# Cross-attention layer on 8 cores: load order, first-chunk projection and first score pairs moved

## The chip, the cores and the metric

The program runs on the 8 cores of one Trainium2 chip. Each core computes one half of the queries (256 of 512) of one of four batch entries; the cores exchange nothing. The metric is the device time in microseconds (us) of the slowest core. On each core TensorE does the matrix products, VectorE and ScalarE move and split data, GpSimd takes some of the elementwise work, and SyncE issues nearly all DMA.

## The reference

```python
def _lora_linear(x, W, A, B):
    return x @ W + SCALING * (x @ A @ B)          # SCALING = 2, rank R = 16
q = _lora_linear(hidden_states, Wq, Aq, Bq).reshape(bsz, q_len, NH, HD)   # (4, 512, 1024), 32 heads of 32
k = _lora_linear(traces, Wk, Ak, Bk).reshape(bsz, t_len, NKV, HD)         # traces (4, 1601, 1024), 8 key/value heads
v = _lora_linear(traces, Wv, Av, Bv).reshape(bsz, t_len, NKV, HD)
# heads to the front, k and v repeated 4 times over their group
scores = jnp.einsum('bhqd,bhtd->bhqt', q, k) / jnp.sqrt(HD)
attn = jax.nn.softmax(scores, axis=-1)
context = jnp.einsum('bhqt,bhtd->bhqd', attn, v)      # back to (4, 512, 1024)
out = _lora_linear(context, Wo, Ao, Bo)
return hidden_states + out
```

## The kernel before

All products run in float32r on operands split into a high and a low part: ScalarE writes the rounded copy (the high part), VectorE or GpSimd subtracts it from the original (the low part), and TensorE adds high x high, high x low and low x high (`TERMS`). Everything below stands in one program per engine, written out by hand; each engine runs its list in order, and semaphores make it wait for the others. SyncE's list holds the DMAs, and a wait in it holds up all loads behind it.

**Query projection.** The contraction over 1024 features runs in `KT` = 8 slices. Slice k of x and of Wq is loaded (`x_raw`, `wq_raw`, four raw slots), split (`x_parts`, `wq_parts`, three slots, in the trace under the name chunk), and multiplied: 24 products of 128x256 into four PSUM banks. The rank-16 part goes beside it: `a_products` gives x A in `xa_bank`, `copy_xa` (ScalarE) and `low_xa` (VectorE) split it, and eight products with `lora_b` close each bank (`q_ready`). The queries are split by `copy_queries` and `low_queries`, and spilled to DRAM (`q_scr`).

**Folding LoRA into the key and value weights.** `fold_product(k)` forms A B of the key and value LoRA for slice k in one of two banks; `fold(k)` on VectorE adds it to the loaded weights `wkv_raw` (`wkv_summed`), which frees the bank two products later; ScalarE and VectorE then split the slice (`split_wkv`, high and low). So fold product k waits until fold k - 2 is added.

**Keys and values.** The transposed context comes in five chunks of 3, 2, 2, 3 and 3 tiles of 128 positions. Each chunk is loaded per slice (`load_ctx`, which waits until the same slice of the chunk before has been split), split by `split_ctx`, and multiplied to keys (two halves of 128 features, `keys_of`) and values (one tile at a time, `values_of`). Of the first chunk GpSimd subtracts the first five slices (`CTX_ON_POOL` = 5), VectorE the rest.

**Attention.** For each key/value head n the keys and queries are stacked by DMA (`k_stack`, `q_stack`: high, high, low in 96 rows), since one product then gives all three terms. First scores go in pairs of 402 columns (`first_scores`), VectorE takes the maximum of a pair (`read_pair`), and PSUM lets TensorE be two pairs ahead. Then second scores, exponentials, context and denominators follow, 13 key tiles for each of 8 heads. The first 23 pairs of head 0 and 1 are mixed into the last products of the last two chunks: `LATE_STEPS` are 8 steps of the last keys and 40 of values, and `late_pairs` spreads the pairs over them from step `NO_PAIRS` = 4 on. Head 0's `k_stack` can be loaded only when the first half of all keys is split (`FIRST_KEYS`). Of the output weights the first three slices (`WO_EARLY`) are loaded and split before the attention; VectorE splits the third one before its first `read_pair`.

The line numbers below are those of the profile.

## Time and profile before

| | |
|---|---|
| time, median of 3 runs | 337.02 us (336.36 to 339.29) |
| the profiled execution | 337.54 us, span of its slowest core 335.8 us |
| spans of the 8 cores | 332.1 to 335.8 us |
| TensorE, VectorE, ScalarE, GpSimd busy | 93%, 64%, 58%, 38% of the span |
| query projection, folds | up to about 40 us |
| keys and values of all chunks | about 40 to 128 us, mixed with the first pairs from 100 us |
| attention and output | from about 125 us |

The profile comes from one execution; its rows are of the slowest core (core 0) unless another is named. A busy share is a mean over stages with different limits, so the stage at hand is read in rows of its own: which engine stands still before an instruction, and what released it. In the rows PE is TensorE, DVE VectorE, ACT ScalarE, POOL GpSimd and SPq SyncE's DMA queue. An entry "[1.78 <-DVE chunk L634]" says that the engine stood 1.78 us before the instruction, until VectorE's instruction of line 634. The length of a run of matmuls contains the drain of its last one, some 0.16 us.

### The profile page before, as it was taken

The page shows a single profiled execution, that of the slowest core. Times are in us where ns is not written, and L with a number is a line of the kernel's source. Part 1 is how long each engine was busy: PE and PEld are TensorE (multiplying, and loading weights), DVE is VectorE, ACT ScalarE, POOL GpSimd, SP SyncE. Part 2 cuts the span into 40 slices and gives each one's busy share as a digit, 9 for nine tenths or more (in the row PEclk, how much of TensorE's full clock was granted, in tenths as well). Part 3 has the DMA queues.
Part 4 walks back from the last instruction along what each step waited for, and adds up shares of the span by engine and source line. Part 5 has one row for each costly group of instructions (what it writes and reads, how often), then busy time and mean ns, then how long its engine had stood idle before and what let it go on. Part 6 is the DMA issues. An engine that isn't in the chain of part 4 may idle for free.

```text
span 335.8 us, 6048 instructions; the slowest of 8 cores (332.1 to 335.8 us)
## 1 busy us (share of the span) xinstructions
PE 311.4 (93%) x2404; PEld 234.0 (70%) x2404; DVE 214.5 (64%) x287; ACT 193.2 (58%) x368; POOL 126.9 (38%) x92
## 2 busy tenths in 40 slices
PE   3799989999979999999999999999999999899995
PEld 3789979999979986666566555655555655566674
DVE  2479891433839997775867868868867964620053
ACT  3375762442821147775766766867847857955620
POOL 2000520110500114466365365554545744725510
PEclk9899979999999999999999999999999999999999
DMA  6997979995083000791981962954985807925833
GB/s 168 250 331 227 247 219 235 268 268 153 0 210 76 0 2 0 133 208 34 187 187 31 174 169 47 191 136 85 166 245 98 156 0 135 203 104 100 152 128 125
DMA packets 22636, 49.08 MB, mean 146 GB/s; under 512 B 2768, under 2 KB 12496, under 8 KB 22608
## 3 DMA queue, kind: packets, MB, share of 16 engines
q1 hardware_dynamic: 18000, 31.92, 34.6%
q0 software_dynamic: 4608, 16.78, 26.8%
q8 instruction: 19, 0.31, 0.4%
q14 instruction: 9, 0.07, 0.1%
HBM read 23.82 MB, written 3.15 MB: 80 GB/s over the span
## 4 chain that ended last, share of the span: by engine, by line
PE 70%; DVE 12%; DMA 9%; ACT 3%; POOL 2%; issue 1%; SPq 1%; ACTq 0%; POOLq 0%
PE bank L956 14%; PE first L929 13%; PE bank L942 13%; PE first L989 7%; DVE part_max L703 6%; PE bank L970 5%; DMA wq_raw<-in_wq 5%; PE bank L851 4%; PE bank L841 4%; PE first L851 3%; PE bank L853 2%; POOL chunk L426 2%; DMA k_stack<-keys 2%; PE first L841 2%; DMA ctx_raw<-in_ctxT 2%; DVE attn_parts L742 2%
## 5 line engine op out<-in xcount | busy, mean ns | idle before, releaser
L584 ACT ACTIVATE probs<-bank 128x512 f32<-128x512 f32 (+1 forms) x208 | 113.3, 597 | 40.3 <-PE bank L942 37.6
L703 DVE TENSOR_REDUCE part_max<-first 128x1 f32<-128x804 f32 x128 | 121.7, 981 | 22.9 <-PE first L929 21.7
L929 PE MATMUL first<-k_stack,q_stack 96*128 96x402 f32 x256 | 69.2, 359 | 9.7 <-DVE part_max L703 7.2
L942 PE MATMUL bank<-q_stack,k_stack 128*128 128x512 f32 (+1 forms) x208 | 74.9, 418 | 1.4 <-ACT probs L584 1.4
L452 POOL TENSOR_TENSOR run_sum<-probs 128x1024 f32<-128x1024 f32 x24 | 58.8, 2448 | 42.7 <-ACT probs L584 24.1
L929 PEld LDWEIGHTS first<-k_stack,q_stack 96*128 96x128 f32 x256 | 44.1, 189 | 27.1 <-DVE part_max L703 16.2
L942 PEld LDWEIGHTS bank<-q_stack,k_stack 128*128 128x128 f32 (+1 forms) x208 | 37.0, 185 | 20.9 <-issue 10.3
L956 PE MATMUL bank<-probs,values 128*32 128x256 f32 (+1 forms) x832 | 51.5, 383 | 0.0
L450 POOL DMA_DIRECT2D run_sum<-probs x32 | 27.8, 870 | 46.3 <-DMA run_sum<-probs 24.0
L956 PEld LDWEIGHTS bank<-probs,values 128*32 128x32 f32 (+1 forms) x832 | 23.7, 109 | 22.2 <-ACT probs L584 8.1
L811 PE MATMUL first<-x_parts,chunk 128*128 128x256 f32 x192 | 28.6, 311 | 7.6 <-ACT chunk L472 5.1
L419 POOL TENSOR_TENSOR values<-v_parts 128x256 f32<-128x256 f32 (+1 forms) x13 | 9.6, 736 | 63.9 <-ACT v_parts L524 63.9
L811 PEld LDWEIGHTS first<-x_parts,chunk 128*128 128x128 f32 x192 | 27.5, 217 | 8.6 <-DVE x_parts L639 4.5
L841 PE MATMUL bank<-chunk,wkv 128*128 128x384 f32 (+2 forms) x168 | 28.5, 326 | 1.6 <-POOL chunk L426 1.6
L841 PEld LDWEIGHTS bank<-chunk,wkv 128*128 128x128 f32 x168 | 27.1, 198 | 2.5 <-DVE wkv L684 1.9
L673 DVE TENSOR_TENSOR chunk<-ctx_raw,chunk 128x256 fp32r<-128x256 f32 (+2 forms) x35 | 15.9, 518 | 19.7 <-ACT chunk L503 19.7
L851 PE MATMUL bank<-wkv,chunk 128*128 128x512 f32 (+1 forms) x64 | 23.6, 396 | 0.0
L452 POOL TENSOR_TENSOR run_sum<-run_sum,probs 128x1024 f32<-128x1024 f32 x8 | 19.9, 2483 | 1.1
L426 POOL TENSOR_TENSOR chunk<-ctx_raw,chunk 128x384 fp32r<-128x384 f32 x5 | 6.7, 1369 | 35.1 <-ACT chunk L503 35.1
L742 DVE TENSOR_TENSOR attn_parts<-attn,attn_parts 128x256 fp32r<-128x256 f32 x8 | 13.8, 1727 | 9.0 <-ACT attn_parts L597 9.0
L727 DVE STREAM_TRANSPOSE attn<-context 128x256 f32<-128x256 f32 x8 | 3.6, 445 | 24.4 <-ACT context L593 24.4
L853 PE MATMUL bank<-wkv,chunk 128*128 128x256 f32 (+1 forms) x64 | 17.9, 280 | 0.0
(83 smaller groups left out, 335.5 us busy)
## 6 DMA issues: line engine op xcount, KB each, us to landing
run_sum<-probs POOLq DMA_DIRECT2D x32, 512.0 KB, 5.4
k_stack<-keys SPq DMA_DIRECT2D x24, 201.0 KB, 4.1
wq_raw<-in_wq SPq DMA_DIRECT2D x7, 512.0 KB, 9.3
ctx_raw<-in_ctxT SPq DMA_DIRECT2D x16, 192.0 KB, 6.7
q_stack<-q_scr SPq DMA_DIRECT2D x24, 128.0 KB, 3.5
wo_raw<-in_wo SPq DMA_DIRECT2D x5, 512.0 KB, 5.4
wq_raw<-in_wkv SPq DMA_DIRECT2D x8, 256.0 KB, 4.0
ctx_raw<-in_ctxT SPq DMA_DIRECT2D x16, 128.0 KB, 4.0
```

The source lines that it names most:

```text
L450: nc.gpsimd.dma_start(run_sum[:, j, :], probs[:, tile, :], accum_op=ALU.add).then_inc(moved[j], 16)
L452: nc.gpsimd.tensor_tensor(run_sum[:, j, :], probs[:, run[0], :] if i == 1 else run_sum[:, j, :], probs[:, tile, :], ALU.add).then_inc(adde ...
L584: nc.scalar.activation(probs[0:rows, t, h * BANK:(h + 1) * BANK], second[j % NSB][0:rows, :], ACT.Exp, scale=SCALE).then_inc(exp_done, 1)
L703: nc.vector.tensor_reduce(part_max[:, u, half:half + 1], first[:, 2 * half:2 * half + 2, 0:CH], AX.XY, ALU.max).then_inc(first_read, 1)
L811: last = nc.tensor.matmul(q_bank[m // 2][:, m % 2 * QN:(m % 2 + 1) * QN], wq_parts[:, k % WQ_PARTS, wp, m * P:(m + 1) * P], x_parts[:, k, ...
L841: last = nc.tensor.matmul(bank[K_BANKS[c][m]][:, 0:n], wkv[:, k, wp, m * P:(m + 1) * P], x[:, xp, k, 0:n], start=k == 0 and i == 0, stop=k ...
L851: nc.tensor.matmul(target[0:rows, :], x[:, 0, k, t0:t0 + rows], wkv[:, k, :, KV:2 * KV], start=k == 0, stop=k == KT - 1)
L853: last = nc.tensor.matmul(target[0:rows, 0:KV], x[:, 1, k, t0:t0 + rows], wkv[:, k, 0, KV:2 * KV], start=False, stop=k == KT - 1, skip_gro ...
L929: last = nc.tensor.matmul(first[:, c, 0:CH], q_stack[n % NS][0:S3, u * P:(u + 1) * P], k_stack[n % NS][0:S3, c * CH:(c + 1) * CH], start=T ...
L942: nc.tensor.matmul(second[j % NSB][0:rows_of(kt), :], k_stack[n % NS][:, kt * P:kt * P + rows_of(kt)], q_stack[n % NS][:, h * BANK:(h + 1) ...
L956: last = nc.tensor.matmul(context_ps[h * HD:(h + 1) * HD, :], values[0:rows, n, kt, :], probs[0:rows, t, h * QN:(h + 1) * QN], start=t == ...
L989: nc.tensor.matmul(o_bank[u], attn_parts[:, k, xp, qt * P:(qt + 1) * P], wo_parts[k][:, wp, nn * BANK:(nn + 1) * BANK], start=k == 0 and i ...
```

## The change

The LoRA loads of the query projection move from behind the third Wq slice to behind the seventh, the fold loads from behind the fourth to behind the eighth, and their splits with them. The first chunk's context loads alternate with those of the key and value weights. The spill of the queries, the output's LoRA, the query stacks and the first two Wo slices are loaded later, the third Wo slice behind head 0's key stack. On TensorE only four folds stand before the first chunk, the other four within it; its keys and values are computed slice by slice, with the values three slices behind. All eight slices of the first chunk are subtracted on GpSimd. ScalarE and VectorE make the copies of x A before all folds, and the splits of the queries behind the third split of wkv. The first pair of scores comes behind all eight steps of the last keys.

```diff
-FOLDS_BEFORE = {(6, 0): (0, 1), (6, 4): (2,), (7, None): (3,), (7, 0): (4,), (7, 4): (5,), (KT, 0): (6,)}
-CTX_ON_POOL = 5
-CTX_BEHIND = {3: (0,), 4: (1,), 5: (2, 3), 6: (4, 5), 7: (6, 7)}
-XA_AFTER = 3
+LORA_AT, FOLD_AT = 6, KT - 1
+FOLDS_BEFORE = {(7, 2): (0,), (7, 6): (1,), (KT, 0): (2,)}
+FOLDS_AHEAD = 4
+CTX_ON_POOL = KT
+QUERIES_AFTER = 2
+VALUES_BEHIND = 3
...
-NO_PAIRS = 4
+NO_PAIRS = KT
...
             for k in range(KT):
                 sp.wait_ge(wq_lo, wq_split(KT - WQ_RAW + k // 2))
                 sp.dma_start(wkv_raw[:, k, :], wkv_in[k * P:(k + 1) * P, :]).then_inc(wkv_loaded[k], 16)
-            for c in (0, 1):
+                load_ctx(0, k)
+            for c in (1, 2):
                 for k in range(KT):
                     load_ctx(c, k)
...
+            for k in range(KT):
+                load_ctx(LATE, k)
+            load_lora(ao, bo)
             sp.wait_ge(q_stored, KT // 2 * 16)
             sp.wait_ge(wkv_lo, KT)
             for n in range(NS):
                 stack_queries(n)
             for k in range(KT):
-                load_ctx(LATE, k)
-            for k in range(KT):
                 load_ctx(NC - 1, k)
+            for j in range(2):
+                load_wo(j)
+            sp.wait_ge(k_lo, FIRST_KEYS)
+            stack_keys(0)
             for j in range(2, WO_EARLY):
                 load_wo(j)
-            sp.wait_ge(k_lo, FIRST_KEYS)
-            for n in range(NS):
+            for n in range(1, NS):
                 stack_keys(n)
...
+            low_xa(0, xa_bank)
             fold(0)
             for k in range(KT):
                 if k + 1 < KT:
                     fold(k + 1)
-                if k == XA_AFTER:
-                    low_xa(0, xa_bank)
                 split_wkv(k)
-            for k in range(CTX_ON_POOL, KT):
-                split_ctx(0, k)
-            low_queries()
+                if k == QUERIES_AFTER:
+                    low_queries()
...
-            fold_product(KT - 1)
+            fold_product(FOLDS_AHEAD - 1)
...
-            for c in range(LATE):
+            for k in range(KT + VALUES_BEHIND):
+                if k < KT:
+                    for m in range(MK):
+                        keys_of(0, m, k)
+                if k + FOLDS_AHEAD < KT:
+                    fold_product(k + FOLDS_AHEAD)
+                if k >= VALUES_BEHIND:
+                    for i in range(ENDS[0]):
+                        values_of(i, k - VALUES_BEHIND)
+            for c in range(1, LATE):
                 for m in range(MK):
                     for k in range(KT):
                         keys_of(c, m, k)
```

TensorE, from the end of the query projection on, before (first is the four banks of the queries, bank<-fold_b a fold product, bank<-chunk,wkv keys of the first chunk):

```order
L821 MATMUL bank<-x_parts,lora_a 96x256 x16
L831 MATMUL bank<-fold_b,fold_a 128x512
L811 MATMUL first<-x_parts,chunk 128x256 x12
L831 MATMUL bank<-fold_b,fold_a 128x512
L811 MATMUL first<-x_parts,chunk 128x256 x12
L831 MATMUL bank<-fold_b,fold_a 128x512
L879 MATMUL first<-lora_xa,lora_b 128x256 x8
L831 MATMUL bank<-fold_b,fold_a 128x512
L841 MATMUL bank<-chunk,wkv 128x384 x48
```

The same place after the change:

```order
L875 MATMUL first<-lora_xa,lora_b 128x256 x8
L827 MATMUL bank<-fold_b,fold_a 128x512
L837 MATMUL bank<-chunk,wkv 128x384 x6
L827 MATMUL bank<-fold_b,fold_a 128x512
L837 MATMUL bank<-chunk,wkv 128x384 x6
L827 MATMUL bank<-fold_b,fold_a 128x512
L837 MATMUL bank<-chunk,wkv 128x384 x6
L827 MATMUL bank<-fold_b,fold_a 128x512
L837 MATMUL bank<-chunk,wkv 128x384 x6
L827 MATMUL bank<-fold_b,fold_a 128x512
L847 MATMUL first<-wkv,chunk 128x512
```

The 48 products of keys, in a row before, now come in steps of six, and fold products 4 to 7 stand between them.

VectorE at the same place, before (wq_raw<-bank adds a fold, wkv<-wq_raw is a split, lora_xa the low part of x A):

```order
L679 SCALAR_TENSOR_TENSOR wq_raw<-bank,wq_raw 128x512
L666 SCALAR_TENSOR_TENSOR lora_xa<-bank,lora_xa 32x256
L684 TENSOR_TENSOR wkv<-wq_raw,wkv 128x512
L679 SCALAR_TENSOR_TENSOR wq_raw<-bank,wq_raw 128x512
L684 TENSOR_TENSOR wkv<-wq_raw,wkv 128x512
L679 SCALAR_TENSOR_TENSOR wq_raw<-bank,wq_raw 128x512
L684 TENSOR_TENSOR wkv<-wq_raw,wkv 128x512
L679 SCALAR_TENSOR_TENSOR wq_raw<-bank,wq_raw 128x512
L684 TENSOR_TENSOR wkv<-wq_raw,wkv 128x512 x2
L673 TENSOR_TENSOR chunk<-ctx_raw,chunk 128x384 x3
L690 TENSOR_TENSOR queries<-first,queries 128x2x256 x4
```

And after:

```order
L664 SCALAR_TENSOR_TENSOR lora_xa<-bank,lora_xa 32x256
L677 SCALAR_TENSOR_TENSOR wq_raw<-bank,wq_raw 128x512 x2
L682 TENSOR_TENSOR wkv<-wq_raw,wkv 128x512
L677 SCALAR_TENSOR_TENSOR wq_raw<-bank,wq_raw 128x512
L682 TENSOR_TENSOR wkv<-wq_raw,wkv 128x512
L677 SCALAR_TENSOR_TENSOR wq_raw<-bank,wq_raw 128x512
L682 TENSOR_TENSOR wkv<-wq_raw,wkv 128x512
L688 TENSOR_TENSOR queries<-first,queries 128x2x256 x4
L677 SCALAR_TENSOR_TENSOR wq_raw<-bank,wq_raw 128x512
L682 TENSOR_TENSOR wkv<-wq_raw,wkv 128x512
```

The low part of x A now stands before all folds, the query splits between the third and the fourth split of wkv, and the three context subtractions are gone.

SyncE's queue before the attention, before:

```order
L325 DMA ctx_raw<-in_ctxT 128x328 x8
L360 DMA wo_raw_early<-in_wo 128x1024
L369 DMA k_stack<-keys 32x1608 x9
```

And after:

```order
L327 DMA ctx_raw<-in_ctxT 128x328 x8
L358 DMA wo_raw_early<-in_wo 128x1024 x2
L364 DMA k_stack<-keys 32x1608 x3
L358 DMA wo_raw_early<-in_wo 128x1024
L364 DMA k_stack<-keys 32x1608 x6
```

The third Wo slice moves from ahead of head 0's key stack to behind it.

## Rows read from the trace of the kernel before

**Rows 1.** The page: span of the slowest core, and busy time of each engine.

```profile
span 335.8 us, 6048 instructions; the slowest of 8 cores (332.1 to 335.8 us)
...
PE 311.4 (93%) x2404; PEld 234.0 (70%) x2404; DVE 214.5 (64%) x287; ACT 193.2 (58%) x368; POOL 126.9 (38%) x92
```

**Rows 2.** TensorE in order of time, core 0: start, length, instruction, [idle before].

```profile
12.54 10.53 PE L811 MATMUL first<-x_parts,chunk 128*128 128x256 f32 x72 [1.78 <-DVE chunk L634]
23.79 5.99 PE L811 MATMUL first<-x_parts,chunk 128*128 128x256 f32 x48 [0.71 <-DVE chunk L634]
...
38.89 1.12 PE L879 MATMUL first<-lora_xa,lora_b 96*128 96x256 f32 x8
39.84 0.39 PE L831 MATMUL bank<-fold_b,fold_a 96*128 96x512 f32 x1
40.08 1.23 PE L841 MATMUL bank<-chunk,wkv 128*128 128x384 f32 x6
...
42.98 0.76 PE L841 MATMUL bank<-chunk,wkv 128*128 128x384 f32 x3 [0.65 <-POOL chunk L426]
44.40 8.07 PE L841 MATMUL bank<-chunk,wkv 128*128 128x384 f32 x36 [0.66 <-POOL chunk L426]
...
60.62 1.59 PE L841 MATMUL first<-chunk,wkv 128*128 128x256 f32 x12
```

**Rows 3.** Two stretches: length, engines' busy time (instructions), granted clock, DMA share, GB/s.

```profile
13.83:17.04 3.21, 3.21 (x17) 3.21 (x16) 1.65 (x2) 0.71 (x2) 0.00 (x0) 0.50 1.04 252
44.69:47.80 3.11, 3.11 (x11) 3.11 (x11) 3.11 (x6) 1.57 (x5) 0.00 (x0) 0.50 0.77 167
```

**Rows 4.** TensorE in order of time, core 1.

```profile
20.62 3.11 PE L811 MATMUL first<-x_parts,chunk 128*128 128x256 f32 x24 [1.79 <-DVE chunk L634]
24.73 5.99 PE L811 MATMUL first<-x_parts,chunk 128*128 128x256 f32 x48 [1.01 <-DVE chunk L634]
...
45.33 6.50 PE L841 MATMUL bank<-chunk,wkv 128*128 128x384 f32 x36 [0.65 <-POOL chunk L426]
```

**Rows 5.** VectorE by line, 38.2 to 43.3 us: count, busy us, mean ns.

```profile
L684 DVE TENSOR_TENSOR wkv<-wq_raw,wkv 128x512 fp32r<-128x512 f32 x4 | 3.9, 997 | 0.0
L679 DVE SCALAR_TENSOR_TENSOR wq_raw<-bank,wq_raw 128x512 f32<-128x512 f32 x3 | 2.1, 688 | 0.1
```

**Rows 6.** Single lines: duration in ns least/median/most, first and last start.

```profile
L684 DVE TENSOR_TENSOR wkv<-wq_raw,wkv x8: 682/743/1489, 31.6 to 41.9; 128x512 fp32r<-128x512 f32 x8
...
L426 POOL TENSOR_TENSOR chunk<-ctx_raw,chunk x5: 1014/1448/1471, 37.6 to 42.8; 128x384 fp32r<-128x384 f32 x5
...
L690 DVE TENSOR_TENSOR queries<-first,queries x4: 673/674/676, 45.5 to 47.3; 128x512 fp32r<-128x512 f32 x4
```

**Rows 7.** One stretch, columns as in rows 3.

```profile
84.00:92.00 8.00, 8.00 (x52) 8.00 (x51) 7.20 (x13) 6.90 (x16) 4.37 (x4) 1.00 0.00 0
```

**Rows 8.** SyncE's queue in order of time: start, length of issue.

```profile
91.85 0.33 SPq L360 DMA_DIRECT2D wo_raw_early<-in_wo  x1
92.28 7.71 SPq L369 DMA_DIRECT2D k_stack<-keys  x9
```

**Rows 9.** ScalarE and VectorE in order of time, before and within the first pairs.

```profile
96.97 1.06 ACT L540 ACTIVATE wo_in_queries<-wo_raw_early 128x1024 fp32r<-128x1024 f32 x1 [1.04 <-DMA wo_raw_early<-in_wo]
...
98.06 1.22 DVE L747 TENSOR_TENSOR wo_in_queries<-wo_raw_early,wo_in_queries 128x1024 fp32r<-128x1024 f32 x1 [1.54 <-ACT wo_in_queries L540]
...
117.65 0.45 DVE L719 STREAM_TRANSPOSE neg_max_t<-neg_max 128x256 f32<-128x256 f32 x1
...
129.89 3.78 DVE L703 TENSOR_REDUCE part_max<-first 128x1 f32<-128x804 f32 x4 [0.19 <-PE first L929]
```

**Rows 10.** TensorE in order of time, core 0: the first pair and the 23rd.

```profile
99.86 0.60 PE L929 MATMUL first<-k_stack,q_stack 96*128 96x402 f32 x2 [1.78 <-DMA k_stack<-keys]
...
123.07 0.53 PE L929 MATMUL first<-k_stack,q_stack 96*128 96x402 f32 x2
123.44 0.40 PE L851 MATMUL bank<-wkv,chunk 128*128 128x512 f32 x1
```

More of the change, by code:

```diff
@@ L336, in _ @@
                     sp.dma_start(wq_raw[:, k % WQ_RAW, :], wq[k * P:(k + 1) * P, :]).then_inc(wq_loaded[k % WQ_RAW], 16)
-                if k == 2:
+                if k == LORA_AT:
                     load_lora(aq, bq)
-                if k == 3:
+                if k == FOLD_AT:
                     sp.dma_start(fold_a_raw[:, :], fold_a_in).then_inc(fold_loaded, 16)
@@ L351, in _ @@
                              queries[:, 2 * i:2 * i + 2, :, :].bitcast(F32)).then_inc(q_stored, 16)
-            for k in range(KT):
-                load_ctx(2, k)
-            sp.wait_ge(q_ready, KT // 2)
-            load_lora(ao, bo)
             def load_wo(j):
@@ L360, in load_wo @@
                 sp.dma_start(wo_raw_of(j), wo[j * P:(j + 1) * P, :]).then_inc(wo_loaded[j % 2], 16)
-            for j in range(2):
-                load_wo(j)
             def stack_keys(n):
@@ L383, in _ @@
             for k in range(KT):
-                load_ctx(LATE, k)
-            for k in range(KT):
                 load_ctx(NC - 1, k)
+            for j in range(2):
+                load_wo(j)
+            sp.wait_ge(k_lo, FIRST_KEYS)
+            stack_keys(0)
             for j in range(2, WO_EARLY):
                 load_wo(j)
-            sp.wait_ge(k_lo, FIRST_KEYS)
-            for n in range(NS):
+            for n in range(1, NS):
                 stack_keys(n)
@@ L543, in _ @@
                 split_wq(k)
-                if k == 3:
+                if k == LORA_AT:
                     split_lora(0)
-                if k == 5:
+                if k == FOLD_AT:
                     split_fold()
+            copy_xa(0, xa_bank)
             for k in range(KT):
                 split_wkv(k)
-                if k == XA_AFTER:
-                    copy_xa(0, xa_bank)
-                for j in CTX_BEHIND.get(k, ()):
-                    split_ctx(0, j)
-            copy_queries()
+                split_ctx(0, k)
+                if k == QUERIES_AFTER:
+                    copy_queries()
             for c in range(LATE):
@@ L751, in _ @@
                 split_wq(k)
-                if k == 3:
+                if k == LORA_AT:
                     split_lora(0)
-                if k == 5:
+                if k == FOLD_AT:
                     split_fold()
+            low_xa(0, xa_bank)
             fold(0)
@@ L759, in _ @@
                     fold(k + 1)
-                if k == XA_AFTER:
-                    low_xa(0, xa_bank)
                 split_wkv(k)
-            for k in range(CTX_ON_POOL, KT):
-                split_ctx(0, k)
-            low_queries()
+                if k == QUERIES_AFTER:
+                    low_queries()
             for c in range(LATE):
```

## Prediction

> **What bounds the kernel now.** The page's first part was read first: TensorE is busy in 93% of the span, VectorE in 64%, ScalarE in 58%, GpSimd in 38%; the run's 337.54 us belongs to a core with a span of 335.8 us (core 0, the slowest; the fastest needs 332.1 us), so 1.74 us lie around the span [rows 1]. The median of the runs shown is 337.02 us, 0.52 below this execution. Only what makes TensorE wait, or run at half clock, can be won.
>
> TensorE's instructions in order of time on core 0 show where it waits ahead of the attention. It stands 1.78 us before the second slice of Wq (start 12.54) and 0.71 us before the fifth (start 23.79); about 1.6 us in three gaps while the first chunk's keys wait for GpSimd's low parts (two of the gaps are at 42.98 and 44.40) [rows 2]; and, far later, 1.78 us before the first score pair, for the copies of keys into k_stack [rows 10]. The granted clock shows two more losses: 0.50 of full speed, the 1.2 GHz level, from 13.83 to 17.04 and from 44.69 to 47.80 us [rows 3]. Both come after waits. The second is priced by the same 36 matmuls on two cores: 8.07 us on core 0, 6.50 us on core 1, where the clock did not fall [rows 2, 4], so 1.57 us. From 125 us on the program is the same, and I leave that part's time unchanged.
>
> **The change part by part.**
>
> *LoRA and fold loads behind Wq.* On core 1 TensorE waits 1.79 us before the fourth slice of Wq and 1.01 us before the fifth [rows 4]; the LoRA loads stand in SyncE's queue ahead of the one, the fold loads ahead of the other. On core 0 the half clock let the loads catch up: slices two to four run from 12.54 to 23.07 without a gap, and only 0.71 us is left [rows 2]. Since wq_parts has three slots that TensorE frees, earlier loads cannot buy more than these waits: 0.7 us on core 0, 2.8 us on core 1. The 1.78 us wait for the second slice stays, for nothing ahead of it moves. The splits of LoRA and fold move with the loads on ScalarE and VectorE; 48 products take 5.99 us [rows 2], 2.92 us a slice without the drain, so slices five to seven end at 23.0 + 3 x 2.92 = 31.7 us, and only then are they needed. I cost them at nothing: the Wq slices themselves were all split in time for that. If the fold loads are late, the eighth slice waits for them; I bound that by the 1.01 us that they cost before.
>
> *Low-rank product, folds and the first chunk.* Here the new order has to be walked through, on core 0. From 31.7 us: the 16 products of x with A, as long as Wq's, 1.95 us, are out at 33.75; ScalarE's copy and VectorE's low part have half the columns of the queries' low parts, which take 0.67 us [rows 6], so I estimate 0.4 us each: 34.6 us, on VectorE now ahead of all folds. That wait costs nothing, because the first fold product comes only behind six more products, at 34.7 us. The eighth slice, three fold products of 0.24 us and eight LoRA products of 0.95 us (starts 38.89, 39.84 and 40.08 [rows 2]) bring TensorE to 38.1, the fourth fold to 38.3 us, against 40.08 us before; four folds (0.96 us) are now paid later, so 0.8 us is gained.
>
> The price of VectorE's steps decides what follows. Adding a fold takes 0.69 us, and I take 0.62 us back to back. The subtraction that splits a slice of wkv takes 0.68 us at least, 1.00 us in the mean over the four that run while GpSimd subtracts too, 1.49 us at most; GpSimd's own takes 1.01 us at least, 1.45 us in the median [rows 5, 6]. The two get in each other's way, and now all eight of GpSimd's subtractions lie beside VectorE's splits. I take 1.00 and 1.45 us. The four low parts of the queries, 2.5 us together, move from behind all splits to behind the third.
>
> VectorE: folds 0 and 1 done at 35.4 and 37.0 us (it waits for TensorE's second fold product), split 0 at 38.0, fold 2 at 38.65, split 1 at 39.65, fold 3 at 40.3, split 2 at 41.3, queries at 43.8, fold 4 at 44.45, split 3 at 45.45, then 1.6 us a pair to 51.3 us.
> TensorE: a step of keys (six matmuls) takes 1.04 us, from 6.50 us for 36 less the last one's drain; a step of values for three tiles 1.04 us, from 52.3 to 60.62 us for eight [rows 2]. Keys 0 start at 38.3 us, keys 1 at 39.75 and keys 2 at 41.35 us, both held some 0.25 us by GpSimd and VectorE, and end at 42.4 us. Next in TensorE's queue is fold product 6, which waits until fold 4 is added and its bank is free: 44.45 us, a wait of 2.05 us. Queued behind it are keys 3, which then wait for split 3 until 45.45 us, 0.75 us more. From there a step with its values takes 2.08 us and VectorE's pair only 1.6 us, so no more waits: 45.45 + 5 x 1.04 + 0.24 + 8 x 1.04 = 59.2 us. Before, the second chunk started at 60.62 us. The gain of the front half on core 0 is **1.5 us**: 0.8 us from the loads; in the chunk some 4 us of gaps and half clock gone and 3.3 us of new waits in their place. Cores whose clock did not fall lose 1 us in the chunk and gain more from the loads, core 1 2.8 - 1.0 = 1.8 us; core 0 stays the slowest.
>
> A rule speaks against putting all these subtractions on GpSimd. The splits beside GpSimd's work took 1.00 us in the mean, up to 1.49 us [rows 5, 6]. The Trainium skill, page "SBUF — State Buffer", section "SBUF: two separate sides", says that VectorE and GpSimd share a pair of ports under an exclusive lock, so that an operation of one with two SBUF inputs blocks the other's for the whole instruction. This trace agrees in the longest split, not in the mean. By the rule in full each split costs what the longest did, which is the second rival below.
>
> *Other loads.* The query spill moves behind the third chunk's loads, the output's LoRA and the query stacks behind the fourth's, the first two Wo slices behind the fifth's. SyncE waits there for context buffers, with these loads queued behind it. I cost it at nothing: no DMA runs from 84 to 92 us [rows 7], eight microseconds of slack for loads of which a Wo slice needs 5.1 us (issued at 91.85, used at 96.97 [rows 8, 9]). Without that cover ScalarE's first Wo copies, and the key copies queued behind them, would wait.
>
> *First pairs and k_stack.* All eight steps of the last keys and two of values now precede the first pair, 2 x 0.43 us (a key step, by columns from the 384-wide one) + 2 x 0.35 us = 1.56 us more work than before. TensorE ran out at 98.08 us and the copies landed about 99.7 us [rows 10], so the 1.78 us wait goes. What is late next is VectorE. The third Wo slice was issued ahead of the copies and landed by 96.97 us; now it stands behind the first head's copies, and VectorE has its subtraction, and the low part of the last keys, queued ahead of its first maximum. ScalarE's copy and the subtraction run from 96.97 to 99.28 us [rows 9]; with 0.5 us for the keys, estimated from 0.68 us for 512 columns, the first maximum starts 2.85 us after the landing. Then 21 maxima at 0.95 us (four in 3.78 us) and 0.6 us for the first head's finish (transpose 0.45 us [rows 9]) precede the 23rd pair. The transfers carry the same bytes as before, and the last landed at 99.7 us; as TensorE needs the copies alone first and SyncE issues Wo's slice back to back with them, I take 99.3 us, and the 23rd pair at 99.3 + 2.85 + 20.55 = 122.7 us against 123.07 us [rows 10]: **0.4 us** gained. Bounds: if Wo lands early enough to hide, TensorE sets the end, 98.08 + 1.56 + 38 steps of 0.35 us and 22 pairs of 0.37 us = 121.1 us, 1.9 us gained; if it lands near 100.8 us, 1.1 us is lost.
>
> **Sum.** 1.5 + 0.4 = 1.9 us: 335.6 us from this execution's 337.54, 335.1 us from the median. I say 335.4 us.
>
> **The rivals.**
> 1. *The waits do not come back.* VectorE's splits at 0.62 us as for the folds: split 3 is ready at 44.1 us, the new waits shrink to about 1.9 us and the chunk ends at 57.9 us, 2.9 us gained; with 1.9 us at the pairs, 4.8 us: 332.7 us (332.2 from the median). For it: the shortest split takes 0.68 us. Against it: GpSimd is now beside every split.
> 2. *Slower: VectorE becomes the bound of the first chunk.* All splits at 1.49 us: split 3 at 47.3 us, split 7 at 55.1 us, and the chunk ends at 61.1 us, 0.3 us later than before. TensorE then stands about 5 us between 38 and 48 us, and if its clock falls again, 1.5 us more: 337.54 + 1.8 = 339.3 us (338.8). It decides from splits of about 1.4 us. For it: the 1.49 us row, and the fall on core 0 behind 1.6 us of gaps. Against it: core 1 kept its full clock behind the same gaps, and the mean is 1.00 us.
> 3. *The order of loads does not help the pairs.* Wo's third slice lands at 100.8 us, 5.1 us behind an issue of its own and the copies' last; the wait moves from the copies to VectorE: 1.5 - 1.1 = 0.4 us gained, 337.1 us (336.6). For it: the queue carries the same bytes.
>
> **How the numbers follow.** The forecast has a chance of 0.50, within 334 and 337 us; rival 1 0.24, rival 2 0.15, rival 3 0.11. A measurement of this kernel tells about 1%, 3.4 us, from no change: faster means below 333.65 us, slower above 340.4 us. Rival 1 lies below but for its upper edge, and a little of the forecast: 0.24. Only the upper end of rival 2, with falls of the clock on a core that had two before, lies above: 0.06. The rest, 0.70, is within 1%. The range from 332.2 to 339.0 us cuts rivals 1 and 2 at their outer parts.
>
> **What would show each step.** Loads: no wait of TensorE before slices four to eight. Chunk: fold product 6 waiting about 2 us for the fold on VectorE, keys 3 for the split; splits of 1.0 us; second chunk starting near 59 us. Pairs: no wait for the copies of keys, but one of about 2 us before the third pair, for a maximum, with VectorE's first maximum some 2.85 us behind the landing of Wo's third slice. I am wrong if TensorE waits in the first chunk for a load, if the clock falls there on most cores, or if anything from 125 us on changes its length.

## The result, and the profile after

The changed kernel takes 343.3 us (median of 4 runs, 342.24 to 343.33), the kernel before 338.15 us beside it (4 runs, 336.36 to 340.77). The ratio estimated from these runs is 1.0128, 95% interval 1.0084 to 1.0172 (the two medians divided give 1.0152): slower by about 1.3%, where 335.4 us and a range up to 339.0 us were forecast. Each experiment below was timed beside the kernel before as well, so between experiments the ratios are compared. Times and ratios are of runs in the faster of two states; one run of the kernel with the filled wait, 371.48 us with one die at a granted clock of 0.82 to 0.84, is left out. The profiled execution took 342.24 us on core 2; before it was 337.54 us on core 0. The first lines of the page after:

```profile
span 340.4 us, 6047 instructions; the slowest of 8 cores (335.7 to 340.4 us)
...
PE 314.4 (92%) x2404; PEld 234.9 (69%) x2404; DVE 213.2 (63%) x284; ACT 194.0 (57%) x368; POOL 130.1 (38%) x95
```

TensorE has as many instructions as before but 3.0 us more busy time, and its span is 4.6 us longer [rows 1]. The same work taking longer points to the clock. Two marks that both kernels have say where it happens: the start of the second chunk, and the first product of the second scores, just behind the 23rd pair [rows 10]. Means over the 8 cores, us, worked out from TensorE's rows in order of time:

```
                                         before    after
start of the second chunk                 59.44    58.12
from there to the first second scores     63.30    68.67
from there to the end of the span        211.35   211.85
idle between 84 and 118 us                 1.20     4.02
cores with a clock fall in 98 to 112 us    0         8
```

The front half gained 1.3 us in the mean (core 0: 60.62 to 58.86, 1.76 us). The stretch with the first pairs lost 5.4 us. What follows is the same within 0.5 us.

**Front half.** TensorE of core 2 in order of time; an entry in brackets is the idle time before, with its releaser:

```profile
7.61 22.57 PE L807 MATMUL first<-x_parts,chunk 128*128 128x256 f32 x164 [1.61 <-ACT chunk L471]
...
40.00 1.32 PE L837 MATMUL bank<-chunk,wkv 128*128 128x384 f32 x6 [0.19 <-DVE wkv L682]
...
42.99 0.51 PE L827 MATMUL bank<-fold_b,fold_a 96*128 96x512 f32 x1 [1.67 <-DVE wq_raw L677]
43.59 2.17 PE L837 MATMUL bank<-chunk,wkv 128*128 128x384 f32 x6
...
59.02 3.03 PE L837 MATMUL first<-chunk,wkv 128*128 128x256 f32 x24
```

The 164 products at 7.61 us reach to the end of the seventh slice of Wq without a gap; the waits of [rows 2, 4] before slices four and five are gone, on every core. Fold product 6 waits 1.67 us for VectorE (1.7 us on all eight cores), and keys 3 (the fourth step of keys) behind it don't wait at all. The six matmuls at 43.59 take 2.17 us instead of some 1.3: the clock fell there on this core, and on three others. From its first keys to the second chunk each of these four cores takes 22.3 to 22.4 us, the other four 20.8 us. On core 0, for which the forecast was worked out, the first keys start at 36.50 us, 1.8 us sooner than forecast:

```profile
36.50 1.32 PE L837 MATMUL bank<-chunk,wkv 128*128 128x384 f32 x6
```

VectorE of core 2 ahead of the wait for fold product 6:

```profile
35.41 1.22 DVE L682 TENSOR_TENSOR wkv<-wq_raw,wkv 128x512 fp32r<-128x512 f32 x1
...
37.14 1.06 DVE L682 TENSOR_TENSOR wkv<-wq_raw,wkv 128x512 fp32r<-128x512 f32 x1
...
38.73 1.21 DVE L682 TENSOR_TENSOR wkv<-wq_raw,wkv 128x512 fp32r<-128x512 f32 x1
39.87 2.47 DVE L688 TENSOR_TENSOR queries<-first,queries 128x512 fp32r<-128x512 f32 x4
...
42.86 0.67 DVE L682 TENSOR_TENSOR wkv<-wq_raw,wkv 128x512 fp32r<-128x512 f32 x1
```

GpSimd's subtractions beside them:

```profile
35.05 1.02 POOL L425 TENSOR_TENSOR chunk<-ctx_raw,chunk 128x384 fp32r<-128x384 f32 x1 [32.61 <-ACT chunk L502]
36.65 1.01 POOL L425 TENSOR_TENSOR chunk<-ctx_raw,chunk 128x384 fp32r<-128x384 f32 x1 [0.58 <-ACT chunk L502]
38.38 1.02 POOL L425 TENSOR_TENSOR chunk<-ctx_raw,chunk 128x384 fp32r<-128x384 f32 x1 [0.72 <-ACT chunk L502]
41.26 0.99 POOL L425 TENSOR_TENSOR chunk<-ctx_raw,chunk 128x384 fp32r<-128x384 f32 x1 [1.86 <-ACT chunk L502]
```

Three splits take 1.06 to 1.22 us. Each of them starts within a subtraction of GpSimd and ends some 0.55 us behind that subtraction's end (36.63 against 36.07 us for the first). The next split, at 42.86 us, runs while GpSimd is idle and takes 0.67 us. The mean of all eight is 0.97 to 1.02 us on every core, where 1.00 us was taken from [rows 5].

**First pairs.** SyncE's queue on core 2 answers to [rows 8]:

```profile
91.44 1.86 SPq L364 DMA_DIRECT2D k_stack<-keys  x3
93.34 0.80 SPq L358 DMA_DIRECT2D wo_raw_early<-in_wo  x1
94.18 4.88 SPq L364 DMA_DIRECT2D k_stack<-keys  x6
```

ScalarE waits 5.89 us for that Wo slice:

```profile
100.22 1.06 ACT L539 ACTIVATE wo_in_queries<-wo_raw_early 128x1024 fp32r<-128x1024 f32 x1 [5.89 <-DMA wo_raw_early<-in_wo]
```

Then VectorE, with the first four maxima behind its subtraction:

```profile
101.30 1.22 DVE L745 TENSOR_TENSOR wo_in_queries<-wo_raw_early,wo_in_queries 128x1024 fp32r<-128x1024 f32 x1 [6.39 <-ACT wo_in_queries L539]
102.45 0.49 DVE L694 TENSOR_TENSOR keys<-bank,keys 128x328 fp32r<-128x328 f32 x1
102.86 3.71 DVE L701 TENSOR_REDUCE part_max<-first 128x1 f32<-128x804 f32 x4
```

TensorE has made two pairs by then and may not make the third before a maximum is read:

```profile
97.90 0.53 PE L934 MATMUL first<-k_stack,q_stack 96*128 96x402 f32 x2
...
98.97 0.54 PE L934 MATMUL first<-k_stack,q_stack 96*128 96x402 f32 x2
...
103.89 0.63 PE L934 MATMUL first<-k_stack,q_stack 96*128 96x402 f32 x2 [3.68 <-DVE part_max L701]
...
125.46 0.53 PE L934 MATMUL first<-k_stack,q_stack 96*128 96x402 f32 x2
```

The wait for the copies of keys [rows 10] is gone and 3.68 us for a maximum stand in its place; over the cores it is 2.46 to 5.49 us. The 23rd pair starts at 125.46 us, 22.60 us behind the first maximum (23.08 us in the mean over the cores), where 20.55 us were worked out. Stretches of core 2, columns as in [rows 3]:

```profile
94.00:95.00 1.00, 1.00 (x9) 1.00 (x8) 0.56 (x1) 0.32 (x1) 0.00 (x0) 1.00 1.01 206
...
97.00:98.00 1.00, 1.00 (x8) 0.92 (x7) 0.00 (x0) 0.00 (x0) 0.00 (x0) 1.00 1.04 420
98.00:99.00 1.00, 1.00 (x8) 0.92 (x7) 0.00 (x0) 0.00 (x0) 0.00 (x0) 1.00 1.20 293
99.00:100.00 1.00, 1.00 (x8) 0.84 (x6) 0.00 (x0) 0.00 (x0) 0.00 (x0) 1.00 0.92 199
...
104.00:106.00 2.00, 2.00 (x9) 1.65 (x10) 2.00 (x3) 0.00 (x0) 0.00 (x0) 0.80 0.01 3
106.00:108.00 2.00, 2.00 (x8) 1.80 (x8) 1.04 (x2) 0.60 (x1) 0.73 (x1) 0.50 0.00 0
```

From 106 to 108 us the granted clock is 0.50, the 1.2 GHz level, and TensorE works on 8 matmuls, where core 2 of the kernel before has 13 in the same two microseconds. The loss has two parts, the wait and the fall behind it.

### The profile page after: what moved, and what is told of

It reads as the page before. It is cut to its first block, busy times and chain, and to the rows that moved or that the text cites. A ratio compares the mean times of both kernels' runs of the same rounds, so it can differ in the third digit from the quotient of the medians.

```text
span 340.4 us, 6047 instructions; the slowest of 8 cores (335.7 to 340.4 us)
## 1 busy us (share of the span) xinstructions
PE 314.4 (92%) x2404; PEld 234.9 (69%) x2404; DVE 213.2 (63%) x284; ACT 194.0 (57%) x368; POOL 130.1 (38%) x95
## 4 chain that ended last, share of the span: by engine, by line
PE 71%; DVE 14%; DMA 8%; ACT 4%; issue 2%; SPq 1%; ACTq 0%; DVEq 0%
PE first L934 13%; PE bank L961 13%; PE bank L947 12%; PE first L807 7%; DVE part_max L701 7%; PE first L994 6%; PE bank L975 5%; PE bank L847 4%; PE bank L837 3%; DMA ctx_raw<-in_ctxT 3%; PE bank L849 2%; DMA wo_raw_early<-in_wo 2%; PE first L847 2%; DMA wo_raw<-in_wo 2%; DMA wq_raw<-in_wq 2%
## 5 line engine op out<-in xcount | busy, mean ns | idle before, releaser
L701 DVE TENSOR_REDUCE part_max<-first 128x1 f32<-128x804 f32 x128 | 120.9, 980 | 22.3 <-PE first L934 21.6
L934 PE MATMUL first<-k_stack,q_stack 96*128 96x402 f32 x256 | 70.0, 363 | 11.4 <-DVE part_max L701 10.7
L934 PEld LDWEIGHTS first<-k_stack,q_stack 96*128 96x128 f32 x256 | 44.4, 191 | 29.8 <-DVE part_max L701 21.1
L807 PE MATMUL first<-x_parts,chunk 128*128 128x256 f32 x192 | 27.1, 304 | 6.4 <-ACT chunk L471 6.4
L807 PEld LDWEIGHTS first<-x_parts,chunk 128*128 128x128 f32 x192 | 26.2, 211 | 7.1 <-DVE x_parts L637 4.8
L837 PEld LDWEIGHTS bank<-chunk,wkv 128*128 128x128 f32 x168 | 25.9, 192 | 1.8 <-DVE wkv L682 1.6
L671 DVE TENSOR_TENSOR chunk<-ctx_raw,chunk 128x256 fp32r<-128x256 f32 (+2 forms) x32 | 14.5, 512 | 18.4 <-ACT chunk L502 18.4
L847 PE MATMUL bank<-wkv,chunk 128*128 128x512 f32 (+1 forms) x64 | 24.7, 410 | 0.0
L425 POOL TENSOR_TENSOR chunk<-ctx_raw,chunk 128x384 fp32r<-128x384 f32 x8 | 9.8, 1245 | 37.6 <-ACT chunk L502 37.6
L523 ACT ACTIVATE v_parts<-bank 128x512 f32<-128x512 f32 (+1 forms) x8 | 4.8, 600 | 24.6 <-PE bank L849 24.6
```

The source lines that it names most:

```text
L701: nc.vector.tensor_reduce(part_max[:, u, half:half + 1], first[:, 2 * half:2 * half + 2, 0:CH], AX.XY, ALU.max).then_inc(first_read, 1)
L807: last = nc.tensor.matmul(q_bank[m // 2][:, m % 2 * QN:(m % 2 + 1) * QN], wq_parts[:, k % WQ_PARTS, wp, m * P:(m + 1) * P], x_parts[:, k, ...
L837: last = nc.tensor.matmul(bank[K_BANKS[c][m]][:, 0:n], wkv[:, k, wp, m * P:(m + 1) * P], x[:, xp, k, 0:n], start=k == 0 and i == 0, stop=k ...
L847: nc.tensor.matmul(target[0:rows, :], x[:, 0, k, t0:t0 + rows], wkv[:, k, :, KV:2 * KV], start=k == 0, stop=k == KT - 1)
L934: last = nc.tensor.matmul(first[:, c, 0:CH], q_stack[n % NS][0:S3, u * P:(u + 1) * P], k_stack[n % NS][0:S3, c * CH:(c + 1) * CH], start=T ...
```

## The experiments

The theory: the third Wo slice, issued behind head 0's key copies, lands so late that ScalarE's copy and VectorE's subtraction of it hold up the first maximum; TensorE waits, and its clock falls. Rivals: the denser row of key steps ahead of the pairs (NO_PAIRS = KT) makes the wait; or the loss comes from the new first chunk.

**Wo slice back ahead of the copies.** In the changed kernel:

```diff
+            for j in range(2, WO_EARLY):
+                load_wo(j)
             sp.wait_ge(k_lo, FIRST_KEYS)
-            stack_keys(0)
-            for j in range(2, WO_EARLY):
-                load_wo(j)
-            for n in range(1, NS):
+            for n in range(NS):
                 stack_keys(n)
```

> The changed kernel with one thing undone: the third Wo slice is issued ahead of head 0's key stack again. Theory A (queue): the loss lies in that order alone, since ScalarE's copy and VectorE's subtraction of this slice stand ahead of VectorE's first maximum. TensorE's wait of 3.7 us before the third pair falls below 1 us, the clock keeps its 2.4 GHz level from 100 to 112 us, and the run is 2 to 3 us faster than before, about 335.5 us. Rival B (density): 23 pairs over 40 steps instead of 44 are too dense for VectorE; the wait before a maximum stays at 3 us or more, 341 to 343 us. Rival C (front): the first chunk or the later loads lose the time; 342 us or more, with the second chunk starting later than before.

Measured: 335.27 us (4 runs) against 338.08 us (10 runs), ratio 0.9904, 0.9876 to 0.9932. VectorE of core 0:

```profile
96.30 1.22 DVE L744 TENSOR_TENSOR wo_in_queries<-wo_raw_early,wo_in_queries 128x1024 fp32r<-128x1024 f32 x1 [0.83 <-ACT wo_in_queries L538]
98.44 0.50 DVE L693 TENSOR_TENSOR keys<-bank,keys 128x328 fp32r<-128x328 f32 x1 [0.92 <-ACT keys L515]
99.03 15.82 DVE L700 TENSOR_REDUCE part_max<-first 128x1 f32<-128x804 f32 x16
```

Sixteen maxima stand back to back, and TensorE has no wait at all between 84 and 118 us on any core. From the second chunk to the first second scores all cores take 62.17 to 62.21 us: that is this stretch without waits, and the rest of the change is a gain of 1%.

**That move alone, in the kernel before:**

```diff
-            for j in range(2, WO_EARLY):
-                load_wo(j)
             sp.wait_ge(k_lo, FIRST_KEYS)
-            for n in range(NS):
+            stack_keys(0)
+            for j in range(2, WO_EARLY):
+                load_wo(j)
+            for n in range(1, NS):
                 stack_keys(n)
```

> The kernel before with one thing of the change alone: head 0's key stack is issued ahead of the third Wo slice. Theory A: VectorE's first maximum waits for that slice, which lands about 7 us after an issue at some 95 us; TensorE waits 4 us or more before the third pair, its clock falls, and the run is 3 to 5 us slower than before, 341 to 343 us. Rivals B and C: the copies land 2 us earlier, the 1.8 us wait for them goes, and the run is the same or up to 1.5 us faster, 336 to 338 us.

Measured: 344.31 us (4 runs), ratio 1.0175, 1.0148 to 1.0201. ScalarE of core 7, and the waits of TensorE there from 94 to 112 us (total, times, longest):

```profile
103.61 1.06 ACT L541 ACTIVATE wo_in_queries<-wo_raw_early 128x1024 fp32r<-128x1024 f32 x1 [6.36 <-DMA wo_raw_early<-in_wo]
```

```profile
PE first L930 <- DVE part_max L704: 5.1, 1, 5.1
```

The waits are 2.65 to 5.13 us, and the clock falls on seven of eight cores. The place of one load undoes the loss in one run and makes it in the other; the new first chunk has no part in it. The run is slower than expected. From the second chunk to the first second scores it takes 68.11 us in the mean against 63.30, a loss of 4.8 us. The second chunk also starts 0.8 us later in the mean, where this program is the same as the kernel before, so that part is not put down to the move.

**Sparser pairs.** The changed kernel with NO_PAIRS back at 4:

```diff
-NO_PAIRS = KT
+NO_PAIRS = 4
```

> The changed kernel with the pairs starting from step 4 again, the rest as changed. Theory A: the first maximum starts when it did, so TensorE only reaches the third pair earlier and waits longer, 5 us or more; the run stays where the changed kernel is, 342 to 344 us. Rival B: with 44 steps for 23 pairs VectorE keeps up, the wait shrinks and the run is 3 us or more faster, 339 us or less.

Measured: 341.91 us, ratio 1.0116, 1.0069 to 1.0162. TensorE of core 7:

```profile
PE first L934 <- DVE part_max L701: 5.3, 1, 5.3
```

Waits of 3.5 to 5.3 us and falls on all cores: density is not the cause of the wait.

**Late load, later split.** The slice stays behind the copies, but its copy and subtraction move behind the first maxima (WO_LOW_STEP is 20):

```diff
-                if i < WO_EARLY:
+                if i < WO_EARLY - 1:
                     wo_high(i)
             for i in range(V_FIRST, NT - 2):
                 copy_values(i)
+                if i == V_FIRST:
+                    wo_high(WO_EARLY - 1)
...
-                if i < WO_EARLY:
+                if i < WO_EARLY - 1:
                     wo_low(i)
...
+                if i == WO_LOW_STEP:
+                    wo_low(WO_EARLY - 1)
```

> The changed kernel, its loads as changed, but the split of the third Wo slice is moved: ScalarE's copy behind the first copy of values of the late chunks, VectorE's subtraction behind step 20 of the late steps, so that the first maxima no longer stand behind it. Theory A: the wait before the third pair goes, no fall of the clock, the copies of keys land before they are needed, and the run is 2.5 to 4 us faster than before, 334 to 335.5 us; a little faster than with the old load order. Rivals B and C: 341 us or more.

Measured: 336.6 us (7 runs), ratio 0.9966, 0.9935 to 0.9997. VectorE of core 3:

```profile
98.17 7.07 DVE L704 TENSOR_REDUCE part_max<-first 128x1 f32<-128x804 f32 x7
105.16 1.22 DVE L748 TENSOR_TENSOR wo_in_queries<-wo_raw_early,wo_in_queries 128x1024 fp32r<-128x1024 f32 x1
```

The load is as late as in the changed kernel, and nobody waits for it. What is left is a wait of 0.65 us, on every core, when the subtraction comes between two maxima; the time is above the 334 to 335.5 us expected, and the stretch up to the second scores takes 63.12 us against 62.19 in the first experiment. So it is the place of the split in the queues of ScalarE and VectorE that turns a late load into a wait.

**Why the slice lands late.** ScalarE's copy of it begins 7.4 to 10.8 us behind the issue of the first key copy in the changed kernel, 9.5 us in the mean; the prediction had 7.0 us (99.3 - 92.28 [rows 8]). This run lets SyncE wait for the slice before it issues the six copies of heads 1 and 2:

```diff
             for j in range(2, WO_EARLY):
                 load_wo(j)
+            sp.wait_ge(wo_loaded[0], 32)
             for n in range(1, NS):
                 stack_keys(n)
```

> The changed kernel, with SyncE waiting for the landing of Wo's third slice before it issues the six key copies of heads 1 and 2. In the changed kernel ScalarE begins its copy of that slice 7.4 to 10.8 us behind the issue of head 0's first key copy, 9.5 us in the mean over the cores. Theory A, the six copies queued behind the slice share the DMA engines with it and delay it: the copy begins about 8 us behind that issue or earlier (the three copies alone take some 3 to 4 us and the slice 4 to 5 us after them), so TensorE waits some 2.5 us before its third pair instead of 4.0 in the mean, the clock falls on fewer cores, and the time is 339 to 341 us. Theory B, the slice is late by what stands ahead of it alone, the three copies and a gap between them and the slice: the copy still begins about 9.5 us behind the issue, the waits stay near 4 us, and the time stays at 342 to 344 us.

Measured: 338.49 us (10 runs) against 338.36 us (13 runs), ratio 1.0004, 0.9975 to 1.0033. SyncE's queue on core 7, the slowest, and ScalarE's copy:

```profile
90.29 1.83 SPq L364 DMA_DIRECT2D k_stack<-keys  x3
92.16 0.90 SPq L358 DMA_DIRECT2D wo_raw_early<-in_wo  x1
98.02 4.46 SPq L364 DMA_DIRECT2D k_stack<-keys  x6
```

```profile
98.03 1.06 ACT L540 ACTIVATE wo_in_queries<-wo_raw_early 128x1024 fp32r<-128x1024 f32 x1 [4.09 <-DMA wo_raw_early<-in_wo]
```

Here the copy begins 98.03 - 90.29 = 7.74 us behind the first issue, over the cores 6.16 to 7.93 us, 7.15 in the mean. With the six copies held back the slice is used 2.3 us sooner (9.5 against 7.15 us): queued behind it, they share the DMA engines with it and delay it. TensorE's wait falls from 4.02 to 1.36 us (0.31 to 2.08), and the clock falls on two cores instead of eight.

**What the fall costs.** The changed kernel with 11 unused products of 128 x 512 columns put into TensorE's wait; their result is read by nothing:

```diff
+                if p == 2:
+                    pe.wait_ge(k_lo, FIRST_KEYS)
+                    for _ in range(11):
+                        nc.tensor.matmul(bank[5], q_stack[0][0:S3, 0:P], k_stack[0][0:S3, 0:BANK], start=True, stop=True)
                 if p >= 2:
                     pe.wait_ge(first_read, p - 1)
```

> The changed kernel with 11 products more, whose result is not used, on TensorE just before its wait for the third pair, 2.4 us of work within a wait of 2.5 to 5.5 us. Theory: the fall of the clock behind that wait comes of the standstill; with the wait filled the clock stays at the 2.4 GHz level on most cores, and the run is 1 to 2 us faster than the changed kernel although TensorE has more to do: 341 to 342 us. If the fall has another cause, or the standstill does not matter, the run stays at 343 us or becomes slower.

Measured: 340.71 us (7 runs), ratio 1.0081, 1.0055 to 1.0107. This interval overlaps the changed kernel's, so what the fill gives back is read from the trace. One stretch on core 2, which kept its clock, then on core 6, which didn't:

```profile
106.00:108.00 2.00, 2.00 (x12) 1.85 (x12) 1.84 (x3) 0.00 (x0) 0.00 (x0) 1.00 0.00 0
```

```profile
106.00:108.00 2.00, 2.00 (x8) 1.80 (x7) 1.14 (x2) 0.60 (x1) 0.73 (x1) 0.50 0.00 0
```

Four cores kept it (left-over idle 0.20 to 1.19 us) and take 65.9 us in the mean from the second chunk to the second scores; four lost it (idle 1.44 to 1.95 us) and take 68.4 us. Of these 2.6 us, 1.1 are the longer idle time, so the fall is worth 1.5 us here. In the changed kernel the stretch takes 68.67 us, 62.19 us of it without waits and 4.02 us of idle time: 2.46 us (1.9 to 3.05 by core) are left for the fall and short waits behind it. The fill didn't give back the whole loss, since it can't make the slice land sooner.

**Parts of the change on the repaired order.** Three runs start from the first experiment. With the pairs as early as before:

```diff
-NO_PAIRS = KT
+NO_PAIRS = 4
```

> The changed kernel with the third Wo slice ahead of the copies again (as in the first experiment) and the pairs starting from step 4 again: the front half of the change and its loads alone. If the late first pair earns something of its own once the order is mended, TensorE waits 0.3 to 2.5 us for the copies of keys as in the kernel before, and the run is 0.5 to 1.5 us slower than that experiment's 335.3 us: 336 to 337 us. If it earns nothing, 335 to 335.6 us.

Measured: 337.66 us (10 runs) against 337.37 us (23 runs), ratio 1.0006, 0.9967 to 1.0045. TensorE of core 7:

```profile
PE first L933 <- DMA k_stack<-keys: 1.9, 1, 1.9
```

The wait for the copies of keys is back, 0.6 to 2.4 us on every core, and the stretch up to the second scores takes 63.63 us in the mean instead of 62.19. So NO_PAIRS = KT does what the prediction says: it covers the copies. By the ratios (1.0006 against 0.9904) the run loses about 1%, more than these 1.4 us; the rest stays unexplained.

With the context subtractions of the first chunk on VectorE:

```diff
-CTX_ON_POOL = KT
+CTX_ON_POOL = 0
...
                 split_wkv(k)
+                split_ctx(0, k)
```

> The first experiment's kernel with all eight subtractions of the first chunk on VectorE, none on GpSimd. If the two engines hinder each other, as the splits of 1.06 to 1.22 us beside GpSimd's work and of 0.67 us alone say, the splits of wkv take 0.67 us throughout, VectorE's row of split and subtraction is as long as the hindered split was, and the run is the same within 1 us: 334.5 to 336.3 us. If GpSimd's help is worth its 8 x 0.5 us, VectorE is that much later and the run is 1.5 to 4 us slower, 337 to 339 us.

Measured: 337.23 us (10 runs), ratio 0.9988, 0.9956 to 1.002. TensorE of core 3 from 30 to 62 us:

```profile
PE bank L827 <- DVE wq_raw L676: 1.6, 1, 1.6
PE bank L837 <- DVE chunk L670: 1.0, 3, 0.7
```

Without GpSimd beside it every split takes 0.68 us, but a subtraction of 0.55 us follows each. The second chunk starts at 58.98 us in the mean, 0.7 us later than in the first experiment (61.63 against 59.58 us on the slowest core), and the clock falls in the first chunk on five cores instead of three. GpSimd's help is worth its price.

With the folds earlier, since VectorE's row of work held the first chunk:

```diff
-LORA_AT, FOLD_AT = 6, KT - 1
-FOLDS_BEFORE = {(7, 2): (0,), (7, 6): (1,), (KT, 0): (2,)}
+LORA_AT, FOLD_AT = 6, 5
+FOLDS_BEFORE = {(7, None): (0, 1), (7, 2): (2,), (7, 6): (3,), (KT, 0): (4,)}
...
-            fold_product(FOLDS_AHEAD - 1)
+            fold_product(FOLDS_AHEAD + 1)
...
-                if k + FOLDS_AHEAD < KT:
+                if 2 <= k < KT - FOLDS_AHEAD:
                     fold_product(k + FOLDS_AHEAD)
```

The copies of x A stand behind the first split of wkv in it.

> The first experiment's kernel with the fold loads ahead of the seventh Wq slice, fold products 0 to 5 ahead of the first chunk (two before the products of x with A), and VectorE's low part of x A behind its first split instead of ahead of all folds. If VectorE's backlog of folds and splits, not the number of products, sets the first chunk, TensorE's wait of 1.7 us before fold product 6 goes, the second chunk starts 1.5 to 3 us earlier, and the run is 1.5 to 2.5 us faster than the first experiment's 335.3 us: 333 to 334 us. If the late fold loads were what the chunk needed, Wq's last slices come late instead and the run is 335 us or more.

Measured: 333.65 us (4 runs, 333.06 to 333.85), ratio 0.986, 0.9819 to 0.9901: faster than both kernels. TensorE of core 5, the slowest:

```profile
27.47 3.11 PE L808 MATMUL first<-x_parts,chunk 128*128 128x256 f32 x24 [0.70 <-DVE chunk L632]
...
41.66 1.33 PE L838 MATMUL bank<-chunk,wkv 128*128 128x384 f32 x6 [0.38 <-DVE wkv L682]
...
55.55 3.03 PE L838 MATMUL first<-chunk,wkv 128*128 128x256 f32 x24
```

The wait for fold product 6 is gone. Some 0.4 us before keys 3 are left on every core, and on this one 0.70 us before the seventh slice of Wq; no core's clock falls in the first chunk. The second chunk starts at 54.82 us in the mean, 3.5 us sooner than in the first experiment. The time shows less of it, since two cores, the slowest among them, are 2 us longer behind the second scores (the last section).

## Why the prediction was wrong, point by point

- *LoRA and fold loads: the waits went as forecast, the gain on core 0 was sized too low.* No core waits before slices three to eight; the wait before the second stays on most. On core 4 a fold product waits 0.77 us for a split of the fold, within the bound of 1.01. On core 0 the half clock of [rows 3] at 13.83 us did not come again, while the working kept it: the first keys start at 36.50 us, and 38.3 us were worked out (the terms as given add up to 38.5).
- *First chunk: the order of the steps held, and the agreement in time is luck.* Splits of 1.00 us came out at 0.97 to 1.02; fold product 6 waits 1.7 us where 2.05 were worked out; keys 3 don't wait where 0.75 us were. The second chunk starts at 58.86 us on core 0 against 59.2. But core 0 came to its first keys 1.8 us sooner than forecast, and lost 1.6 us in the chunk to a fall of the clock (22.4 us against 20.8 on the cores without one) that the forecast did not have; such falls came on four of eight cores. Where there was none, 20.8 us stand against 20.9 (59.2 - 38.3), with shorter waits and longer steps. Rival 2 (VectorE as the bound, 61.1 us) did not come, and rival 1 (no waits) neither, though the last experiment does away with the longest wait by other means.
- *The port rule: the trace agrees with it, and the forecast misread it.* The Trainium skill, page "SBUF — State Buffer", section "SBUF: two separate sides", says that of a GpSimd operation that reads SBUF and a VectorE operation with two SBUF inputs, the one that starts first holds a shared pair of ports for its whole instruction, and the other is blocked. The trace of the changed kernel agrees: of the 64 splits on its eight cores 48 start within a GpSimd subtraction, and each of these ends 0.54 to 0.56 us behind that subtraction's end, whether the split took 0.68 or 1.51 us. The other 16 splits take 0.67 us. So a split is held for what is left of the subtraction in which it starts. The forecast took the rule to mean 1.49 us for every split (its second rival) and saw it refuted by the mean of 1.00 us; that this mean came out again, from splits of 0.67 to 1.51 us that now start at other moments, is luck.
- *Other loads: nearly held.* On core 6 ScalarE waits 0.61 us at 82.50 us for the last chunk's context, which is queued behind the query stacks. Against the second chunk's start the first key copy is issued up to 0.9 us later than before (core 6), 0.4 us in the mean of this trace and 0.1 us in the first experiment's, which has the same loads there. No matmul waits for that directly, but the slice of Wo behind the copies comes as much later.
- *First pairs and k_stack: the step that failed.* Its words: "as TensorE needs the copies alone first and SyncE issues Wo's slice back to back with them, I take 99.3 us", 7.0 us behind the first copy's issue, with 100.8 us as the outer bound, 8.5 us. Measured: 9.5 us in the mean. The sum let the slice and the three copies, now in the other order, be done at about the time at which they had been done before (99.7 us [rows 10]), and left out the six copies of 201 KB behind the slice, which now run beside it and take 2.3 us from it. With those held back it is 7.15 us. The Trainium skill, page "DMA: Bandwidth & Descriptors", section "Two DMAs through the same engine are not ordered", says that descriptors of one queue start in order but are pipelined, so that a later one may be done before an earlier one. This fits the run: copies issued later slow a load issued earlier. The first maximum starts 2.64 us behind ScalarE's copy (forecast 2.85), and TensorE waits before the third pair, for a maximum, as forecast. From the first maximum to the 23rd pair it is 23.08 us in the mean, where the sum has 20.55. Cores that kept their clock in the runs with the slice alone and with the filled wait take 21.1 us, so 0.5 us of this is the sum's own and some 2.0 us are the falls. Together: 35.2 us from the first key copy's issue to the 23rd pair, 30.4 forecast; 2.45 us of the difference lie ahead of ScalarE's copy, 2.5 behind the first maximum.
- *No price for the clock there.* The forecast put about 2 us of waiting before the third pair and nothing behind it. Waits of 2.46 to 5.49 us brought a fall on all eight cores, 1.5 to 2.5 us more. Rows 3 had shown such falls behind waits; the working used them in the first chunk and not at the pairs.
- *The sum.* In place of 0.4 us gained, the pairs lost 5.4 us in the mean. Rival 3 named the mechanism, with a landing at 100.8 us and no clock: 337.1 us was too low by 6 us. With the slice ahead of the copies, the pairs give 62.19 us for the stretch instead of 63.85 on core 0 before: 1.7 us gained, near the outer bound of 1.9, and the time is 335.27 us.

## What to carry to other kernels

A load that is moved behind others on one queue also ran beside those queued after it here: take its landing from all bytes in flight, not from the bytes ahead. Where GpSimd and VectorE hold each other up, price an instruction by what is left of the other's when it starts, not by a mean of other moments. Before moving a load, look who stands behind its first use in an engine's row; either the load goes first, or its use goes behind the work that the critical engine waits for. And a wait that grows on TensorE is to be priced with the clock fall that may follow it, here about half as much again (2.0 us in the mean behind waits of 4.02).

## What the runs showed of the hardware that was not expected

- Within ten transfers of one queue (nine copies of 201 KB, one load of 512 KB) the rate went from 206 GB/s (94 to 95 us, core 2) to 420 (97 to 98 us) and back to 199 (99 to 100 us), with the DMA engines about fully busy all along.
- The length of a standstill alone did not decide on a clock fall: 2.65 us (the second experiment, core 2) and 2.08 us (the wait for the slice, core 0) passed without one, 1.56 and 1.89 us (cores 6 and 7 there) did not. In the first chunk of the changed kernel the same wait of 1.65 to 1.68 us was followed by a fall on four cores and by none on the other four.
- A VectorE split that starts within a GpSimd subtraction ends 0.54 to 0.56 us behind that subtraction's end (48 splits of the changed kernel), and takes 0.67 us where it does not. With all subtractions on VectorE (the run with CTX_ON_POOL = 0) all 64 splits take some 0.68 us (0.69 at most).
- On a few cores the span behind the second scores is some 2 us longer, 213.2 to 213.9 us instead of about 211, with the granted clock at 0.83 from 290 to 300 us on core 2 of the changed kernel. These are nine of the 88 cores in the eleven traces, and just these nine show a stretch at half clock between 196 and 300 us. It comes in kernels with and without the late slice (in the fastest one too), so it is not put down to the change; what starts it stays open.
